# Windowed attention block on one core: VectorE's zeroing removed, position products on quarters of TensorE, and evacuations, a table load and V products moved

### What does this kernel compute?

```python
# x (4, 16, 16, 192); 12 heads of 16; windows of 14x14, image padded to 28x28
h = layer_norm(x, ln1_g, ln1_b)
win = window_partition(h)                      # 16 windows of 196 positions
q, k, v = heads(win @ qkv_w + qkv_b)
attn = (q * 16**-0.5) @ k.T
rel_h = einsum("bhwc,hkc->bhwk", q, rel_pos_h[coords])   # position products
rel_w = einsum("bhwc,wkc->bhwk", q, rel_pos_w[coords])
attn = softmax(attn + rel_h[..., :, None] + rel_w[..., None, :])
x = x + window_unpartition((attn @ v) @ proj_w + proj_b)
m = layer_norm(x, ln2_g, ln2_b)
out = x + gelu(m @ fc1_w + fc1_b, exact) @ fc2_w + fc2_b
```

### What was edited?

The queries' rows 64 to 127 are no longer zeroed on VectorE: the load of the window masks now writes all 16 rows that no other load writes (zeros included) and is issued after GpSimd has made the low parts of the weights. The position table is block diagonal over four heads rather than eight; the products of heads 0-7 are formed in 64x64 quarters of TensorE, twice as many matmuls, in an order in which four in turn use the four quarters. Heads 8-11 share this table, and GpSimd makes 4 slices of it rather than 8 and 4. The evacuation of the products of heads 8-11 is moved from the place of their matmuls to behind the maxima of heads 1 and 2 (`place`). ScalarE's exponential table is loaded before head 0's first maximum. One V product more is placed among head 0's maxima (5 first, then 3), and 2 warming matmuls there are left out.

```diff
 PV_PARTS = 3
-WARM_FIRST, WARM, WARM_HEADS, WARM_MAXROW = 20, 5, 4, 3
-V_FIRST, V_BEFORE = 6, (2, 4)
+WARM_FIRST, WARM, WARM_HEADS, WARM_MAXROW = 20, 5, 2, 3
...
-    queries = np.zeros((3, T), np.float32)
+    queries = np.zeros((PAD, T), np.float32)
...
-        first += [("rel", d, e) for d in range(2) for e in range(2)] + [("qk", 2, 0), ("qk", 2, 1)]
+        first += [("rel", d, e) for e in range(2) for d in range(2)] + [("qk", 2, 0), ("qk", 2, 1)]
...
+        for e in range(2):
+            steps.insert(steps.index(("maxrow", e + 1, 0)) + 1, ("place", e))
...
-            elif s[0] != "warm" and (s[0] != "pv" or s[2] == 0):
+            elif s[0] not in ("warm", "place") and (s[0] != "pv" or s[2] == 0):
...
-        def place(n):
-            return 2 * (n % HPT) + n // HPT
+        def rows_of(n):
+            g = n % HA // HPT
+            return slice(64 * g + n % HPT, 64 * g + 64, STEP)
...
-            first = of[:, 0:256].rearrange("p (g x j d) -> p x d j g", g=2, x=2, j=HPT)
+            first = of[:, 0:256].rearrange("p (g x j d) -> p x g d j", g=2, x=2, j=HPT)
             last = of[:, 256:2 * C].rearrange("p (x j d) -> p x d j", x=2, j=HPT)
-            pairs = [(first[:, x], to[:, 128 * x:128 * x + 128].rearrange("p (d j g) -> p d j g", d=HD, g=2)) for x in range(2)]
+            pairs = [(first[:, x], to[:, 128 * x:128 * x + 128].rearrange("p (g d j) -> p g d j", d=HD, g=2)) for x in range(2)]
...
-            tile, rows_ = (1, slice(place(n), 128, HA)) if n < HA else (2, slice(64 + n - HA, 128, HB))
+            tile, rows_ = (1, rows_of(n)) if n < HA else (2, slice(64 + n - HA, 128, HB))
...
-            src = a[place(n):128:HA, d] if n < HA else b[64 * d + n - HA:64 * d + 64:HB]
-            if n == 0:
-                eng.wait_ge(queries_zeroed, 1)
+            row = 64 * ((n // HPT + d) % 2 if n < HA else d)
+            rows_ = slice(row + n % HPT, row + 64, STEP)
+            src = a[rows_, d] if n < HA else b[rows_]
...
-            sp.dma_start(rel_raw[:], rel_t.unsqueeze(1).to_broadcast([HD, HA, 2, OFFS])).then_inc(rel_loaded, 16)
-            sp.dma_start(relb_raw[:], rel_t.unsqueeze(1).to_broadcast([HD, HB, 2, OFFS])).then_inc(relb_loaded, 16)
+            for half in range(2):
+                sp.dma_start(rel_raw[64 * half:64 * half + 64], rel_t.unsqueeze(1).to_broadcast([HD, HB, 2, OFFS])).then_inc(rel_loaded, 16)
...
-            nc.gpsimd.memset(relb_table[:, :, OFFS:, :], 0.0).then_inc(tables_zeroed, 1)
...
             load_constants(slice(0, 1), keys_loaded)
-            pool.wait_ge(queries_zeroed, 1)
-            pool.dma_start(augq[ROW_MASK[0]:ROW_MASK[2] + 1:STEP], c_queries.unsqueeze(1).to_broadcast([3, RING, T])).then_inc(masks_loaded, 16)
             pool.wait_ge(normed1[0], 1)
             for k in range(4):
                 for n in range(2):
@@ -522,15 +518,13 @@
                     of, to = weight_columns(w_ab[:, n], wsplit[:, 2 * n + 1])[k]
                     _, hi = weight_columns(w_ab[:, n], wsplit[:, 2 * n])[k]
                     nc.gpsimd.tensor_tensor(to, of, hi, ALU.subtract).then_inc(w_lo, 1)
+            pool.dma_start(augq[ROW_MASK[0]:ROWS:STEP], c_queries.unsqueeze(1).to_broadcast([PAD, RING, T])).then_inc(masks_loaded, 16)
             load_constants(slice(1, RING), more_keys_loaded)
-            pool.wait_ge(rel_loaded, 16)
+            pool.wait_ge(rel_loaded, 32)
             pool.wait_ge(misc_loaded, 16)
-            pool.wait_ge(tables_zeroed, 2)
-            for j in range(HA):
+            pool.wait_ge(tables_zeroed, 1)
+            for j in range(HB):
                 nc.gpsimd.tensor_scalar_mul(rel_table[:, :, 0:OFFS, j], rel_raw[:], head_of_row[:, j:j + 1]).then_inc(rel_placed, 1)
-            pool.wait_ge(relb_loaded, 16)
-            for j in range(HB):
-                nc.gpsimd.tensor_scalar_mul(relb_table[:, :, 0:OFFS, j], relb_raw[:], head_of_row4[:, j:j + 1]).then_inc(relb_placed, 1)
             pool.wait_ge(tok_lo_b, B)
             nc.gpsimd.memset(shared[:, half_shared:v_end + NH * VD], 0.0).then_inc(v_zeroed, 1)
             pool.wait_ge(v_zeroed, 1)
@@ -670,6 +664,8 @@
             act.wait_ge(v_zeroed, 1)
             for s in steps:
...
                 b, _ = turn.get(s, (None, 0))
+                if s == ("max", 0, 0):
+                    ready(ACT.Exp)
                 if s[0] == "v":
                     _, c, half = s
                     ps = arrive(act, s)
@@ -678,9 +674,9 @@
                         last = nc.scalar.copy(v[0:keys, 3 * c + m, :, 0:HD],
                                               ps[0:keys, (m % 2) * C:(m % 2 + 1) * C].rearrange("p (h d) -> p h d", d=HD))
                     last.then_inc(drained[b], 1)
-                elif s[0] == "relb":
+                elif s[0] == "place":
                     for d in range(2):
-                        rel_hi_part(s, rows_b(d), relb_hi[rows_b(d)], d, s[1], relb_hi_done)
+                        rel_hi_part(("relb", s[1]), rows_b(d), relb_hi[rows_b(d)], d, s[1], relb_hi_done)
...
-                    if n == 0:
-                        ready(ACT.Exp)
                 elif s[0] == "score":
...
-            nc.vector.memset(augq[64:128].bitcast(F32), 0.0).then_inc(queries_zeroed, 1)
...
-                elif s[0] == "relb":
+                elif s[0] == "place":
                     for d in range(2):
-                        last = rel_lo_part(s, rows_b(d), relb_lo[rows_b(d)], relb_hi[rows_b(d)], d, s[1], relb_hi_done, 2 * s[1] + d + 1)
-                    last.then_inc(drained[b], 1)
-                    for k in range(2) if s[1] else ():
-                        pv_bank, m = turn[("pv", k, 0)]
-                        dve.wait_ge(drained[pv_bank], m - 1)
-                        nc.vector.memset(bank[pv_bank][:, 0:IMG], 0.0).then_inc(pv_zeroed, 1)
+                        last = rel_lo_part(("relb", s[1]), rows_b(d), relb_lo[rows_b(d)], relb_hi[rows_b(d)], d, s[1], relb_hi_done, 2 * s[1] + d + 1)
+                    pv_bank, m = turn[("pv", s[1], 0)]
+                    last.then_inc(drained[pv_bank], 1)
+                    dve.wait_ge(drained[pv_bank], m - 1)
+                    nc.vector.memset(bank[pv_bank][:, 0:IMG], 0.0).then_inc(pv_zeroed, 1)
...
@@ -974,33 +966,35 @@
                 w = [wsplit[:, n, 128 * i:128 * i + 128] for n in range(4)]
                 fill(("qk", i, half), split_product(ps[:], *w, lambda t: t[:, images(half)], 2 * half + 2))
-            def position(ps, i, d, k, at, heads):
+            def position(ps, half, i, d, k, at):
                 o = WS - 1 - at % WS
-                rows_ = slice(0, HD * heads)
+                rows_ = slice(64 * half, 64 * half + 64)
                 q = q_full[rows_, i].rearrange("p (b h w) -> p b h w", h=H, w=W)
-                return nc.tensor.matmul(ps[:, 64 * k:64 * k + 64], (rel_table if heads == HA else relb_table)[rows_, d, o:o + PAD],
+                return nc.tensor.matmul(ps[:, 64 * k:64 * k + 64], rel_table[rows_, d, o:o + PAD],
                                         q[:, :, at, :] if d == 0 else q[:, :, :, at], start=True, stop=True)
-            def relative(d, e):
-                if d == e == 0:
-                    pe.wait_ge(rel_placed, HA)
+            def relative(e):
+                if e == 0:
+                    pe.wait_ge(rel_placed, HB)
                     pe.wait_ge(q_placed, 1)
                     pe.wait_ge(full_placed, 1)
-                ps = claim(pe, ("rel", d, e))
+                ps = [claim(pe, ("rel", d, e)) for d in range(2)]
                 for k in range(8):
-                    ins = position(ps[rows_a(d)], 0, d, k, 8 * e + k, HA)
-                fill(("rel", d, e), ins)
+                    for d in range(2):
+                        for half in range(2):
+                            ins = position(ps[d][rows_b((half + d) % 2)], half, 0, d, k, 8 * e + k)
+                        if k == 7:
+                            fill(("rel", d, e), ins)
             def relative_b(e):
                 if e == 0:
                     pe.wait_ge(q_placed, 3)
-                    pe.wait_ge(relb_placed, HB)
                 ps = claim(pe, ("relb", e))
                 for k in range(8):
                     for d in range(2):
-                        ins = position(ps[rows_b(d)], 1, d, k, 8 * e + k, HB)
+                        ins = position(ps[rows_b(d)], 0, 1, d, k, 8 * e + k)
                 fill(("relb", e), ins)
             def values_of(c, half):
@@ -1029,8 +1023,8 @@
                 elif key[0] == "qk":
                     pe.wait_ge(w_lo, 2 * key[1] + 2)
                     queries_keys(*key[1:])
-                else:
-                    relative(*key[1:])
+                elif key[1] == 0:
+                    relative(key[2])
             def score_max(n, u):
@@ -1097,9 +1091,10 @@
                 key = ("pv", n, 0)
                 if u == 0:
                     claim(pe, key)
+                    if n < 2:
```

(32 more changed lines are left out.)

### What did one profiled run look like?

One profiled execution on the slowest core, in us unless ns is written; L12 is line 12 of the kernel. 1 busy time (PEld: TensorE's weight loads), 2 busy tenths in 40 slices (PEclk: granted clock), 3 DMA queues, 4 the chain that ended last, 5 costly groups with the idle time before them and its releaser, 6 DMA issues.

```text
span 159.0 us, 3738 instructions
## 1 busy us (share of the span) xinstructions
PE 140.2 (88%) x1411; PEld 115.0 (72%) x1411; DVE 97.8 (62%) x234; ACT 85.4 (54%) x203; POOL 63.5 (40%) x122
## 2 busy tenths in 40 slices
PE   6918779999694967999999999898799899999993
PEld 2306359988683855788888888786587699998993
DVE  4989996461838657577777877551348996920010
ACT  0339916486265344476777878758664454406300
POOL 8408998839994541146555350000000504100000
PEclk9997899999999555899999999999999999999999
DMA  5990499567469714055544200000400000011011
GB/s 152 276 177 2 108 215 174 145 153 197 114 187 246 205 56 134 0 178 178 159 152 155 71 5 1 7 1 4 135 19 0 0 0 0 4 49 49 0 49 50
DMA packets 9425, 15.13 MB, mean 95 GB/s; under 512 B 3294, under 2 KB 6606, under 8 KB 9408
## 3 DMA queue, kind: packets, MB, share of 16 engines
q0 software_dynamic: 2752, 7.59, 20.0%
q1 hardware_dynamic: 5552, 6.57, 14.7%
q10 hardware_dynamic: 1104, 0.74, 1.9%
HBM read 5.74 MB, written 0.79 MB: 41 GB/s over the span
## 4 chain that ended last, share of the span: by engine, by line
PE 72%; DVE 12%; ACT 11%; issue 4%; ACTq 0%; DVEq 0%
PE bank L957 16%; PE bank L1177 10%; PE bank L981 7%; PE bank L1083 7%; PE bank L1114 6%; PE bank L1051 6%; DVE augq L823 3%; PE bank L1056 3%; DVE nm L869 3%; PE bank L1071 3%; PE bank L1121 2%; PE bank L1164 2%; PE bank L1087 2%; PE bank L1161 2%; ACT shared L626 2%
## 5 line engine op out<-in xcount | busy, mean ns | idle before, releaser
L869 DVE TENSOR_REDUCE nm<-bank 98x2 fp32r<-98x392 f32 (+1 forms) x72 | 39.5, 598 | 17.5 <-PE bank L1057 10.6
L710 ACT ACTIVATE probs<-bank 98x392 f32<-98x392 f32 (+1 forms) x72 | 31.1, 487 | 12.9 <-ACT nm_row L689 6.4
L395 POOL DMA_DIRECT2D augk<-qk_hi x24 | 11.7, 489 | 22.1 <-PE bank L1091 16.7
L1051 PE MATMUL bank<-augk,augq 127*98 127x196 f32 x96 | 18.3, 283 | 2.3 <-DVE nm L869 2.3
L1083 PE MATMUL bank<-augq,augk 128*98 128x196 f32 x96 | 19.3, 285 | 0.4 <-ACT probs L710 0.4
L581 POOL TENSOR_TENSOR x_sb<-x_sb,rows 128x192 f32<-128x192 f32 x8 | 4.7, 614 | 37.2 <-DVE xn L449 37.2
L1177 PE MATMUL bank<-probs,shared 128*128 128x192 f32 x96 | 16.1, 326 | 0.0
L1177 PEld LDWEIGHTS bank<-probs,shared 128*128 128x128 f32 x96 | 15.7, 190 | 0.2
L1051 PEld LDWEIGHTS bank<-augk,augq 127*98 127x98 f32 x96 | 13.4, 181 | 2.9 <-issue 2.4
L736 ACT ACTIVATE shared<-bank,cols 128x512 f32<-128x512 f32 x12 | 8.0, 690 | 11.8 <-PE bank L957 11.8
L957 PE MATMUL bank<-tok,fc_hi_w 128*128 128x256 f32 (+1 forms) x48 | 13.5, 347 | 0.7 <-DVE tok L791 0.5
(11 more groups left out here) (105 smaller groups left out, 282.3 us busy)
## 6 DMA issues: line engine op xcount, KB each, us to landing
augk<-qk_hi POOLq DMA_DIRECT2D x24, 76.2 KB, 2.7
augq<-qk_hi SPq DMA_DIRECT2D x24, 64.0 KB, 2.6
augk<-c_keys POOLq DMA_DIRECT2D x1, 1525.0 KB, 11.2
augq<-rel_lo POOLq DMA_DIRECT2D x16, 64.0 KB, 3.0
augq<-rel_hi SPq DMA_DIRECT2D x16, 64.0 KB, 3.0
augk<-qk_lo POOLq DMA_DIRECT2D x12, 76.2 KB, 2.6
augq<-qk_lo SPq DMA_DIRECT2D x12, 64.0 KB, 2.8
probs<-w_fc SPq DMA_DIRECT2D x1, 576.0 KB, 4.2
```

The costliest lines, as they stand in the source:

```text
L395: eng.dma_start(to.bitcast(F32), of.bitcast(F32)).then_inc(moved, 16)
L710: nc.scalar.activation(e[0:rows_, at], ps[0:rows_, 0:at.stop - at.start], ACT.Exp, scale=HD ** -0.5).then_inc(drained[b], 1)
L869: nc.vector.tensor_reduce(to, src.rearrange("p (s k) -> p s k", s=2), AX, ALU.max, negate=True).then_inc(drained[b], 1)
L1051: ins = nc.tensor.matmul(ps[0:HALF, half * GRID:(half + 1) * GRID], part(q, u, half), k[:, u * IMG:u * IMG + GRID], start=True, stop=True)
```

### What were the times without the change?

| what | value |
|---|---|
| time, median of 3 runs | 162.18 us (160.33 to 162.34) |
| profiled execution | 160.79 us, span 159.0 us |
| TensorE busy in the span | 140.2 us (88%) |
| VectorE, ScalarE, GpSimd busy | 97.8, 85.4, 63.5 us |
| loads of x, issue to landing | 3.5 us on SyncE's queue, 3.7 us on ScalarE's (median); the last is issued by 1.77 us |
| last position part of head 0 issued on GpSimd | 34.91 us, landing median 3.0 us |
| VectorE waiting for ScalarE's relb_hi | 4.5 us in four waits, the longest 2.5 us |
| chain, share by engine | PE 72%, DVE 12%, ACT 11%, issue 4% |

### What was predicted before the run?

The prediction took one chain to bound the kernel ahead of the heads, and TensorE from head 0 on, except where step order holds it up. Gains of 2.6 + 3 + 4.5 = 10.1 us gave 152.1 us, between 148.8 and 157.0.

### Did it help?

Run time went down by 5.3%.

The changed kernel takes 152.82 us (median of 4 runs, 152.48 to 157.92), against 161.28 us for the kernel before (median of 4, 160.33 to 162.34). The ratio is 0.947, with a 95% interval of 0.937 to 0.957. The profiled execution took 152.48 us, with a span of 150.7 us against 159.0. Some executions of a kernel are slower than its others (157.92 us here, 158.90 and 159.22 of six with only the zeroing put back, 155.79 of four with the row halves in turn); the medians count them, and the ratios don't.

What follows compares the result with a forecast made beforehand.

Steps and rivals of the forecast that it cites:

- Start of turning: Ahead of the heads: without the zeroing, turning waits only for the identity in misc, at about 9.7 instead of 12.37 us; gain 2.6 us.
- Position products on quarters: Position products of heads 0-7: 128 instructions on four quarters take about 4 us if row halves overlap, against 7.29 us before.
- Without overlap: Less likely case for the position products of heads 0-7: row halves don't overlap, and the 128 instructions take 7.9 us.
- The stretch from turning to the first maximum: Faster position products, one V product and two warming matmuls fewer, less later evacuation and DMAs: gain 3 us up to first maximum.
- Head 0: ScalarE's table and relb copies no longer stand between its exponentials or hold VectorE's maxima: gain 4.5 us, the least certain term.
- The pauses: Part of the head 0 term: 2.5 us of TensorE's pauses gone.
- The clock: Part of the head 0 term: 2 us gained where TensorE ran mostly at 1.2 GHz rather than 2.4, after pauses.
- The exponential table: In head 0, ScalarE no longer puts the table load between its exponentials; counted within the 4.5 us, without its own size.

### Why was the prediction right?

The kernel was forecast to come out at 152.1 us, between 148.8 and 157.0, and came out at 152.82 us, from 161.28. **Two parts of the change give most of the 8.5 us.** With ScalarE's and VectorE's copies of the position products of heads 8-11 put back behind their matmuls the kernel took 157.14 us (ratio to the kernel before 0.974, where the whole change gives 0.947): 2.8% of the time. With the zeroing and the old mask load put back it took 157.26 us (0.968): 2.2%. Everything else together is left with about 0.4%, if the parts add up; the interval of each ratio is 0.6 to 1.0% wide to either side.

That the forecast came within 0.7 us is in part luck. It added up 10.1 us of gain, 1.6 us more than was measured, and took them from 162.18 us, 0.9 us above the later median of the kernel before. Two of its three terms were too large.

- **Start of turning: 2.6 us forecast, 3.00 measured.** The mechanism was right. The zeroing went, the statistics ran as x landed, and the DMA of misc, which holds the identity, set the start of turning, at 9.37 us instead of 12.37. (Its landing was put at 9.7 us, where an issue at 3.00 and 6.3 us under way add up to 9.3.) That it would be passed on whole was not: the position products began only 1.23 us earlier in the trace.
- **What that step missed: the clock.** TensorE has a stretch of about 3.4 us at a granted clock of 0.50, or 1.2 GHz, early in both kernels, after waits (3.83 us before; 1.19, 1.51 and 0.48 us after). It lay on turning and warming matmuls before, and on the products of queries and keys after, where 13 instructions took 5.07 us instead of 3.52: 1.55 us. With the zeroing put back the stretch went back to turning and warming.
- **Undoing this part costs more than its delay, and where the rest goes is not isolated.** With zeroing and old mask load put back the kernel lost 3.5 us (2.2% of 161.3), although its position products began only 1.2 us later. In the trace TensorE then waited 1.6 us for the DMA of rel_hi, a position part of head 0's queries, ahead of the first maximum, and 1.7 us for that of head 0's maxima; the changed kernel's trace has neither wait. But with only the copies put back, and no zeroing, both waits stand there as well, 1.4 and 1.2 us, so they aren't the zeroing's alone. Nor does it show that the larger mask load was in the way: with the zeroing back, either mask load gives the same ratio within the interval (0.965 with the larger, 0.968 with the smaller).
- **Position products on quarters: about 4 us of TensorE forecast, 3.78 measured, from 7.29.** Row halves do overlap: the same 64 products with one half of the rows after the other took 6.08 us. (Without overlap 7.9 us had been forecast, 62 ns an instruction; it was 48 ns.) So 2.3 us of the 3.5 us are overlap of the rows. The Trainium skill, in "TensorE: Matmul & The Clock Gate", section "The mechanism", says that a weight load for a row group that doesn't conflict is pulled ahead of matmuls in flight; the trace agrees, with 3.78 us against 6.08 for the same instructions in another order. In the kernel's time it shows little: 153.70 us against 152.82, within the interval.
- **The stretch from turning to the first maximum: 3 us forecast, 1.96 measured** (26.92 - 24.96): 3.35 us gained in the position products, 0.38 behind them, less 1.77 lost ahead of them, 1.55 of it at the lower clock. One V product and two warming matmuls less gave nothing that shows: with them put back the ratio is 0.947 as well.
- **Head 0: 4.5 us forecast, 3.3 measured** (first maximum to head 1's product with V, 29.04 us before and 25.78 after). The pauses were sized well: 2.5 us forecast, 2.90 measured (6.01 us idle to 3.11). The clock was oversized: 2 us forecast, 0.36 us less busy time measured, and this with one V product more in the stretch. The 1.2 GHz stretch shrank from 13.7 to 6.8 us, but in the one before TensorE stood idle for 2.4 us, which a faster clock doesn't shorten, and 2.03 us were small position products, which take 1.97 us at full clock. Against the changed kernel with the copies put back, which has the same instructions, the split is 2.64 us of pauses and 1.59 us of busy time at the lower clock.
- **The chain of the pause**, seen with the copies put back: ScalarE's four copies (1.6 us) wait for TensorE's products, VectorE's four subtractions (0.75 us for two and 1.00 us for the last two) for ScalarE, the reductions of the maxima stand behind them on VectorE, and TensorE stands 2.15 us before it can gather the maxima. Moved behind the maxima of heads 1 and 2, the copies find their products long finished.
- **The exponential table was no part of it.** The prediction had it among what held head 0. Late or early, with the copies back, the time from head 0's maxima to head 1's is 8.77 and 8.80 us. In the kernel before the table was loaded by 46.80 us, and the position products that the copies behind it wait for ended at 47.08.

**What stays open.** The same DMA lands at different times in kernels whose instructions ahead of it are the same. From the first issue of rel_hi to the first maximum it took 34.33 - 29.19 = 5.14 us in the changed kernel and 35.31 - 28.84 = 6.47 us with the copies put back, which come later in the list; with zeroing and old mask load put back it took 36.96 - 30.63 = 6.33 us. So of the 2.6 us by which the first maximum was later there, 1.4 us are a later issue, and the rest is no more than kernels without the zeroing differ by.

The DMA of head 0's maxima (4 KB) is waited for exactly in the four traces where the load of fc1's weights (768 KB) is asked for at most 0.21 us behind it, or before it. It was asked for 1.46 us behind in the changed kernel, 1.67 us behind with the row halves in turn, 0.78 us behind in the kernel before, and 0.66 us behind with copies and table put back, all without a wait. It was asked for 0.21 us behind with V products and warming put back, 0.07 us behind with the copies put back, 0.09 us before with zeroing and old mask load put back, and 1.13 us before with the zeroing alone; the waits were 1.0, 1.2, 1.7 and 1.7 us. That agrees with the Trainium skill, "DMA: Bandwidth & Descriptors", section "Issuing engines are not separate DMA queues", by which DMAs of all issuing engines run and interleave on the same 16 engines. No run moved that load by itself, so it is an ordering that fits, not a cause shown. Each kernel has one trace.

### What carries over to other kernels?

Where engines follow one list of steps, put an evacuation behind the point where its input is surely finished and just ahead of where its output is needed, not behind its producer: the kernel took 157.14 us with the copies behind their matmuls (156.33 with the late table as well) and 152.82 us with them moved. A saving early in a chain can be worth less or more further on: 3.00 us at the start of turning were 1.23 us at the position products, mainly because a stretch at the lower clock fell elsewhere, and giving them up again cost some 3 us in the whole kernel. Follow the milestones through the whole trace before summing the gain. What one group of instructions saves isn't what the kernel saves: 2.3 us of position products were 1.2 us at the first maximum, and 0.9 us in the median, which is within the interval.

### What did the runs show of the hardware that was not expected?

- The 32 instructions of the 64x64 position products of heads 8-11 took 1.97 us at a granted clock of 1.00 and 2.03 us within a stretch at 0.50 (both in the kernel before), while two instructions of a score (L1083) took 0.43 and 0.65 us. Whatever bounds the small products of one row half, it isn't TensorE's clock. The row at the lower clock:

```profile
54.49 2.03 PE L981 MATMUL bank<-shared,relb_table 64*64 64x64 f32 x32
```

- 128 such instructions over two row halves took 3.78 us, 30 ns each, and 6.08 us, 48 ns each, with the halves in turn.
- The length of the stretch at 1.2 GHz in head 0 varied between 6.8 us and about 17 us (46.2 to 63.3 us with the copies put back), with the pauses ahead of it and inside it. With the zeroing alone put back it came as two stretches of about 3.4 us (47.6 to 51.0 and 57.8 to 61.2 us).
